# A decoder layer of Mamba, slot attention and a spiking MLP: Silu gate, x2 summed on TensorE, last scan chunk in halves, plain mixer residual

**Trace summary.** How to read it: one execution, slowest core, us unless ns; L and a number is a source line. 1 busy time by engine, 2 the same in 40 slices (tenths; PEclk the granted TensorE clock), 3 DMA queues, 4 the chain that set the end, 5 groups by cost and what they waited for, 6 DMA issues and landing times. The chain is left out here.

```text
span 1732.0 us, 16356 instructions
## 1 busy us (share of the span) xinstructions
PE 1365.4 (79%) x5480; PEld 802.3 (46%) x5480; DVE 1366.1 (79%) x1522; ACT 969.6 (56%) x1523; POOL 882.1 (51%) x440
## 2 busy tenths in 40 slices
PE   4464778777888789877898788886888788888787
PEld 1344444444455445554455445553455545554354
DVE  3899688977788897978887897888978898885335
ACT  2643565637674666727755566737756476653522
POOL 0566357644666265645665265654755356660100
PEclk9665887888998889997998889997999799999988
DMA  4733433315231442306322343216322253310000
GB/s 162 257 134 109 149 135 122 109 47 212 97 110 61 161 146 96 111 14 230 123 97 73 121 164 106 97 36 221 121 97 73 98 172 112 106 48 2 12 0 25
DMA packets 64875, 188.96 MB, mean 109 GB/s; under 512 B 6304, under 2 KB 22560, under 8 KB 64832
## 3 DMA queue, kind: packets, MB, share of 16 engines
q1 hardware_dynamic: 64832, 188.43, 31.3%
HBM read 183.62 MB, written 4.78 MB: 109 GB/s over the span
## 5 line engine op out<-in xcount | busy, mean ns | idle before, releaser
L488 POOL TENSOR_TENSOR reg_a<-reg_a,cb 128x1024 f32<-128x1024 f32 x256 | 603.0, 2366 | 382.0 <-DVE reg_a L1362 381.9
L1362 DVE TENSOR_TENSOR_SCAN reg_a<-reg_a,pb 128x1024 f32<-128x1024 f32 x256 | 584.9, 2285 | 15.5 <-ACT reg_a L1088 2.2
L740 PE MATMUL py<-ident,reg_a 128*128 128x128 f32 x2048 | 297.7, 295 | 121.8 <-POOL reg_a L488 121.8
L1088 ACT ACTIVATE reg_a<-dt,neg_a 128x511 f32<-128x511 f32 x512 | 335.3, 710 | 64.8 <-DVE reg_a L1362 64.1
L740 PEld LDWEIGHTS py<-ident,reg_a 128*128 128x128 f32 x2048 | 254.5, 152 | 227.3 <-POOL reg_a L488 171.3
L1353 DVE TENSOR_TENSOR pb<-bb,pb 128x1024 f32<-128x1024 f32 x256 | 314.6, 1229 | 23.5
L454 POOL TENSOR_TENSOR xs<-xs,hT 128x1024 f32<-128x1024 f32 x24 | 56.6, 2360 | 146.8 <-ACT xs L1015 146.8
L723 PE MATMUL pc<-w_pr,reg_m 128*128 128x256 f32 x384 | 102.1, 414 | 26.1 <-ACT reg_m L1024 25.2
L627 PE MATMUL px<-hT,whh 128*128 128x512 f32 x252 | 121.4, 604 | 0.0
L1007 ACT ACTIVATE xs<-px,half_b 128x512 f32<-128x512 f32 x63 | 41.0, 685 | 134.7 <-PE pb L632 85.2
L715 PE MATMUL pc<-x2T,w_fc 128*128 128x512 f32 x192 | 102.7, 661 | 6.7 <-DVE reg_y L1381 5.1
(11 more groups left out here) (245 smaller groups left out, 2365.8 us busy)
## 6 DMA issues: line engine op xcount, KB each, us to landing
bb<-bc_rows SPq DMA_DIRECT2D x256, 512.0 KB, 3.6
cb<-bc_rows SPq DMA_DIRECT2D x64, 512.0 KB, 5.9
xin<-x_in SPq DMA_DIRECT2D x9, 512.0 KB, 3.6
xs<-x_in SPq DMA_DIRECT2D x8, 512.0 KB, 3.5
x_out<-reg_m SPq DMA_DIRECT2D x5, 512.0 KB, 3.4
w_in<-w_inT_in SPq DMA_DIRECT2D x1, 1024.0 KB, 6.0
w_fc<-w_fcT_in SPq DMA_DIRECT2D x1, 1024.0 KB, 10.9
w_pr<-w_prT_in SPq DMA_DIRECT2D x1, 1024.0 KB, 13.1
```

The lines of the kernel that those rows point to most:

```text
L488: pool.tensor_tensor(h[:, g % HR], h[:, g % HR], cb[:, 2 * q:2 * q + 2], ALU.mult).then_inc(s["hc_done"], 1)
L740: mm = pe.matmul(py[:, cols_], h[:, g % HR, j, cols_], ident[:], is_transpose=True, start=(q == 0 and j == 0 and i2 == 0), stop=(q == PAIR ...
L1088: ins = act.activation(d_a[:, g % DR, j, 1:], dt[:, c, 1:], ACT.Exp, scale=neg_a[:, c * NS + n + j:c * NS + n + j + 1])
L1362: dve.tensor_tensor_scan(h2[:, g % HR], d_a2[:, g % DR], pb[:, 1:3, :].rearrange("p a t -> p (a t)"), 0.0, ALU.mult, ALU.add).then_inc(s[" ...
```

**Starting point.**

- time before: 1736.26 us, median of 3 runs (1735.0 to 1737.15)
- profiled execution: 1733.85 us, span 1732.0 us
- busy share of the span: TensorE 79%, VectorE 79%, ScalarE 56%, GpSimd 51%
- scans, VectorE, 256 of 1024 elements: 584.9 us busy, 2285 ns each
- multiplications ahead of the scans, VectorE, 256: 314.6 us busy, 1229 ns each
- multiplications by C, GpSimd, 256: 603.0 us busy, 2366 ns each

**Reference program.**

```python
# x: (8, 512, 256), ctx: (8, 64, 256), float32. layernorm has no weights outside the mixer.
def mixer(x):                                    # DIN 512, 16 states, conv of 4 taps
    u, z = split(layer_norm(x, ln_g, ln_b) @ W_in.T)
    u = silu(causal_conv(u, conv_w) + conv_b)
    dt_in, Bm, Cm = split(u @ W_x.T)             # 16, 16, 16
    dt = softplus(dt_in @ W_dt.T + dt_bias)
    h[t] = exp(dt * -exp(A_log)) * h[t-1] + dt * Bm * u      # per channel and state
    y = (sum_n h * Cm) + u * D
    return x + (y * silu(z)) @ W_out.T
def slots(s, ctx):                               # three rounds: normed attention over ctx, GRU cell
    for _ in range(3): s = gru(attend(rmsnorm(s), rmsnorm(ctx)), s)
    return s
def ffn(x):
    y = square(relu(x @ W_fc.T)) @ W_proj.T
    return sum_of_5_spike_steps(y) / 5
x = layernorm(x + mixer(x))                      # x1
x = layernorm(x + slots(x, ctx))                 # x2
x = layernorm(x + ffn(x))
```

**Patch.**

- u: ScalarE computes `Silu(u)` in place. Before, it computed `tanh(u/2)` and VectorE then `(tanh + 1) * u`; the halves folded into `w_x`, `D` are gone, `w_out` carries 0.25 (with the sz still doubled) and x is no longer doubled in the residual, whose norm uses `LN_EPS / 4`.
- x2: TensorE adds x1 into the bank of the transposed slots by four matmuls with the identity, and ScalarE copies the sum out. Before, VectorE added x1.
- The last chunk: the last group's multiplication by C is split between GpSimd (one state) and VectorE (the other), and the copy, the back transposes, the `D` term and the gate are done in halves, the gate by VectorE and not by GpSimd.
- The out projection of the four chunks is placed in the table (positions 32, 34, end); before, all followed the last position.
- The transposes and copies of x2 move from the end of a turn into positions 1 and 2 of the next.
- SyncE waits for the B and C rows to be in DRAM after the engines have met, and not before.
- Many positions in the table move by one to three.

```diff
-                      (28, ("cand_h", 2, 1), ("down", 1, 3)), (29, ("cand_x", 2, 0), ("cand_x", 2, 1), ("turn",)), (30, ("final", 0)),
-                      (31, ("u", 0), ("u", 1)), ("end", ("u", 2), ("u", 3), ("final", 2)))
+                      (22, ("up", 1, 2), ("up", 1, 3), ("down", 1, 0), ("down", 1, 1)), (24, ("colsum", 2), ("gate_h", 2, 1), ("spread", 2)),
...
+                      (26, ("gate_h", 2, 2), ("gate_h", 2, 3), ("gate_x", 2, 2), ("gate_x", 2, 3), ("cand_h", 2, 0), ("cand_h", 2, 1)),
+                      (27, ("down", 1, 2)), (28, ("cand_x", 2, 0), ("down", 1, 3)), (29, ("cand_x", 2, 1), ("turn",)),
+                      (30, ("final", 0), ("u", 0), ("u", 1)), (32, ("outp", 0)), (34, ("outp", 1), ("u", 2)),
+                      ("end", ("u", 3), ("outp", 2), ("outp", 3), ("xp",)))
...
-        at("dve", ("start", ("ctx", 0), ("spike", 0), ("ctx_norm",)), ("head", ("spike", 1), ("spike", 2), ("spike", 3), ("spike", 4), ("spike", 5)),
-                      (1, ("score", 0)), (("mid", 3), ("soft", 0)), (3, ("zed", 0), ("recol", 0)), (4, ("out_stats",), ("zed", 1), ("renorm", 0)),
+        at("dve", ("start", ("spike", 0), ("spike", 1), ("spike", 2)), ("head", ("ctx", 0), ("ctx_norm",), ("spike", 3), ("spike", 4), ("spike", 5)),
+                      (1, ("score", 0)), (("mid", 3), ("soft", 0)), (3, ("recol", 0)), (("mid", 4), ("zed", 0)), (4, ("out_stats",), ("renorm", 0)),
...
+                      (23, ("score", 2), ("next_stats",), ("soft", 2)), (24, ("recol", 2)), (("mid", 25), ("renorm", 2)), (25, ("down", 1, 1)),
+                      (("mid", 26), ("next_shift",)), (("mid", 28), ("hold", 2)), (28, ("down", 1, 3)), (30, ("final", 0)), (("mid", 32), ("conv", 0)),
+                      ("end", ("final", 1), ("conv", 2)))
...
@@ SyncE
-                sp_.wait_ge(s["bc_out"], 32)          # in keep_rows, ahead of the meeting
...
                 if mamba:
+                    sp_.wait_ge(s["bc_out"], 32)
+                    sp_.sem_clear(s["bc_out"])
...
@@ TensorE
-                                mm = pe.transpose(px[:, i2 // 2, o:o + P], hT[:, e, i2 * P:(i2 + 1) * P], ident[:])
+                                pe.matmul(px[:, i2 // 2, o:o + P], hT[:, e, i2 * P:(i2 + 1) * P], ident[:], is_transpose=True,
+                                          start=(i2 % 2 == 0 and e == 0), stop=False, skip_group_check=True)
+                        for i2 in range(TT):
+                            o = (i2 % 2) * E
+                            mm = pe.matmul(px[:, i2 // 2, o:o + E], ident[:], x1[:, i2], start=False, stop=True, skip_group_check=True)
...
@@ ScalarE
-                act.activation(uth[:, c % 2], u2[:, c], ACT.Tanh, scale=0.5).then_inc(s["uth_ready"], 1)
+                act.activation(u2[:, c], u2[:, c], ACT.Silu).then_inc(s["u_ready"], 1)
...
+                    act.activation(x2[:].rearrange("p i e -> p (i e)"), px[:].rearrange("p a t -> p (a t)"), ACT.Copy).then_inc(s["xs_done"], 1)
...
@@ VectorE
-                dve.scalar_tensor_tensor(u2[:, c], uth[:, c % 2], 1.0, u2[:, c], ALU.add, ALU.mult).then_inc(s["u_ready"], 1)
...
-                        dve.tensor_tensor(x2v, px[:].rearrange("p a t -> p (a t)"), x1[:].rearrange("p i e -> p (i e)"),
-                                          ALU.add).then_inc(s["xs_done"], 1)
...
+                        if g == GROUPS - 1:
+                            dve.wait_ge(s["scan_done"], GROUPS)
+                            dve.wait_ge(s[f"cb_in{PAIRS - 1}"], 16)
+                            dve.tensor_tensor(h[:, g % HR, 1], h[:, g % HR, 1], cb[:, 2 * PAIRS - 1], ALU.mult).then_inc(s["hc_last"], 1)
...
+                        if chunk_end(g) == DT - 1:
+                            c = DT - 1
+                            for half in range(2):
+                                at = slice(half * 2 * P, (half + 1) * 2 * P)
+                                dve.wait_ge(s["half_back"], half + 1)
+                                dve.scalar_tensor_tensor(yv[:, c, at], u2[:, c, at], col("D", c), back_bank[half][:, at], ALU.mult, ALU.add).then_inc(s["half_added"], 1)
+                            for half in range(2):
+                                at = slice(half * 2 * P, (half + 1) * 2 * P)
+                                dve.wait_ge(s["half_added"], half + 1)
+                                dve.tensor_tensor(yv[:, c, at], yv[:, c, at], sz[:, c, at], ALU.mult).then_inc(s["yz_last"], 1)
...
-                        dve.scalar_tensor_tensor(xres[:, i2], xres[:, i2], 2.0, op_bank(i2), ALU.mult, ALU.add).then_inc(s["res_done"], 1)
+                        dve.tensor_tensor(xres[:, i2], xres[:, i2], op_bank(i2), ALU.add).then_inc(s["res_done"], 1)
```

More of the change, by code:

```diff
@@ L290, in at @@
                 plan[(engine, position)] = steps
-        at("pe", ("head", ("load",), ("ctx", 1), ("ctx", 2), ("ctx", 3)), (1, ("norm", 0), ("gate_h", 0, 0)), (3, ("zed", 0)),
-                      (4, ("colsum", 0), ("zed", 1), ("gate_h", 0, 1), ("spread", 0), ("gate_x", 0, 0), ("gate_x", 0, 1), ("gate_h", 0, 2)),
+        at("pe", ("head", ("load",), ("ctx", 1), ("ctx", 2), ("ctx", 3), ("norm", 0)), (1, ("gate_h", 0, 0), ("x2t", 0), ("x2t", 1)),
+                      (3, ("colsum", 0), ("zed", 0)), (4, ("gate_h", 0, 1), ("zed", 1), ("spread", 0)),
+                      (5, ("gate_x", 0, 0), ("gate_x", 0, 1), ("gate_h", 0, 2)),
                       (6, ("gate_h", 0, 3), ("gate_x", 0, 2), ("gate_x", 0, 3), ("cand_h", 0, 0)), (7, ("zed", 2), ("cand_h", 0, 1)),
-                      (8, ("zed", 3), ("cand_x", 0, 0), ("cand_x", 0, 1)), (9, ("up", 0, 0)), (10, ("up", 0, 1)), (11, ("norm", 1)), (12, ("up", 0, 2)),
+                      (8, ("zed", 3), ("cand_x", 0, 0), ("cand_x", 0, 1)), (9, ("up", 0, 0)), (10, ("norm", 1), ("up", 0, 1)), (11, ("up", 0, 2)),
                       (13, ("up", 0, 3), ("gate_h", 1, 0)), (14, ("down", 0, 0), ("colsum", 1), ("gate_h", 1, 1), ("spread", 1)),
@@ L302, in decoder_layer @@
-                      (26, ("gate_h", 2, 2)), (27, ("gate_h", 2, 3), ("gate_x", 2, 2), ("gate_x", 2, 3), ("cand_h", 2, 0), ("down", 1, 2)),
-                      (28, ("cand_h", 2, 1), ("down", 1, 3)), (29, ("cand_x", 2, 0), ("cand_x", 2, 1), ("turn",)), (30, ("final", 0)),
-                      (31, ("u", 0), ("u", 1)), ("end", ("u", 2), ("u", 3), ("final", 2)))
+                      (17, ("down", 0, 3), ("cand_h", 1, 0), ("cand_h", 1, 1)), (18, ("cand_x", 1, 0)), (19, ("cand_x", 1, 1)),
+                      (20, ("up", 1, 0), ("up", 1, 1)), (21, ("norm", 2), ("gate_h", 2, 0)),
@@ L305, in decoder_layer @@
+                      ("end", ("u", 3), ("outp", 2), ("outp", 3), ("xp",)))
         at("act", ("start", ("ctx", 0)), ("head", ("load",), ("ctx", 1)), (0, ("sq", 0), ("ctx", 2), ("ctx", 3), ("rest",), ("norm", 0)),
[L306 removed]
+                      (1, ("sp_exp",), ("x2t", 0)), (2, ("weigh", 0), ("sp_ln",), ("x2t", 1)), (3, ("zed", 0)), (4, ("zed", 1)),
                       (5, ("gate_x", 0, 0), ("gate_x", 0, 1), ("reset", 0)), (6, ("gate_x", 0, 2), ("gate_x", 0, 3)), (7, ("zed", 2), ("keep", 0)),
[L308 removed]
@@ L309, in decoder_layer @@
[L309 to L312, removed]
@@ L322, in decoder_layer @@
-        at("pool", ("start", ("ctx", 0), ("spike", 0)), (3, ("dt", 1)), (4, ("out_stats",), ("dt", 2), ("dt", 3)), (6, ("keep", 0)), (8, ("cand", 0)),
-                      (17, ("keep", 1)), (18, ("cand", 1)), (24, ("next_stats",)), (27, ("keep", 2)), (28, ("cand", 2)), (33, ("final", 1)))
+                      (8, ("out_norm",), ("zed", 3), ("cand", 0)), (9, ("up", 0, 0)), (10, ("sq", 1), ("norm", 1), ("up", 0, 1)), (11, ("up", 0, 2)),
+                      (12, ("up", 0, 3)), (13, ("weigh", 1)), (15, ("gate_x", 1, 0), ("down", 0, 1)),
@@ new lines, in decoder_layer @@
+                      (16, ("gate_x", 1, 1), ("reset", 1), ("gate_x", 1, 2), ("gate_x", 1, 3), ("keep", 1)), (17, ("down", 0, 3)),
+                      (19, ("cand", 1), ("up", 1, 0)), (20, ("up", 1, 1), ("sq", 2), ("norm", 2)), (22, ("up", 1, 2)), (23, ("up", 1, 3)),
+                      (24, ("weigh", 2), ("keep_x2",)), (26, ("gate_x", 2, 0), ("gate_x", 2, 1), ("reset", 2), ("next_norm",)),
+                      (27, ("gate_x", 2, 2), ("gate_x", 2, 3)), (28, ("keep", 2)), (29, ("cand", 2), ("turn",)), (30, ("final", 0)),
@@ L324, in decoder_layer @@
+        at("pool", ("start", ("ctx", 0), ("spike", 0)), (3, ("dt", 1), ("dt", 2), ("dt", 3)), (5, ("out_stats",)), (6, ("keep", 0)), (8, ("cand", 0)),
+                      (17, ("keep", 1)), (18, ("cand", 1)), (22, ("next_stats",)), (28, ("keep", 2), ("cand", 2)), (30, ("final", 1)))
         SPIKE_STEPS = ("spike", "out_stats", "out_shift", "out_norm")
-        FFN_STEPS = ("up", "down", "keep_x2")
-        MAMBA_STEPS = ("next_stats", "next_shift", "next_norm", "turn", "u", "conv", "uth", "ugate", "sp_exp", "sp_ln", "dt", "rest", "zed")
+        FFN_STEPS = ("up", "down", "keep_x2", "x2t")
@@ L328, in reads_before @@
```

(116 more changed lines are left out.)

67 lines of the change are left out of this document (23 added, 44 removed).

**Estimate beforehand.** The prediction took VectorE to set the pace and the serial tail the turn's end: 28 us from seven turns plus 20 from eight, 48 us, less 1 or 2 in the drain, giving 1689 us, range 1662 to 1718.

**Outcome.** Faster: a run takes 2.2% less time than it did.

The new kernel takes 1697.78 us (median of 4 runs, 1696.32 to 1699.65) against 1736.62 us: a ratio of 0.978, with a 95% interval of 0.976 to 0.980. Its profiled span is 1697.8 us against 1732.0 us. Here are that page's line of busy times and one of its groups, the scans.

A forecast was written before the change was run, and what follows sets the result against it.

The forecast's parts named there:

- 28 us for the scan stages: Scan stage: shorter waits of VectorE save about 4 us in each of seven turns, 28 us in all.
- 20 for the turns' ends: From the last scan to the next turn's first matmul: 2.5 us saved in each of eight turns, 20 us.
- VectorE sets the pace.: Whole turn: VectorE carries the scans and their inputs and issues in order, so each wait delays every later scan.
- Two named waits that "should mostly go", 3 to 5 us a turn.: Scan stage: VectorE's waits for softmax weights (2.52 us) and candidate matmuls (2.55 us) mostly go, 3 to 5 us a turn.
- x1 added on TensorE, counted as zero.: Transposed slots: identity matmuls and ScalarE's copy add about 2 us, VectorE's 1.23 us addition goes; counted as zero.
- The end of the turn, 2 to 3 us.: Serial tail of 23.2 us after the last scan: 2 to 3 us shorter a turn, in eight turns.
- SyncE's wait for the rows of B and C: Turn's end: the round trip of B and C leaves the meeting; VectorE's norm then ends the turn, at about 1173.6.
- The Silu's own table load: Between convolution and x projection: part of the strongest way to slower, each turn 1 us longer, 1744 us; slower 0.04.
- The drain, "1 or 2 us".: End of the program: the transposes of x2 are now added there, taking 1 or 2 us off the gain.

**Why the time came out inside the range, and for another reason than the sum gave.**

The forecast was 1689 us, 1662 to 1718; the time is 1697.78 us. Direction and range were right, and much of the sum behind them was not. It had 28 us for the scan stages and 20 for the turns' ends; they gave 21.7 and 15.2. That these lie so near is luck, as most of the gain came through a wait that stood in neither term.

**The main cause.** One step of ScalarE stood too late. In the kernel before, ScalarE squared the fourth hidden block of the MLP at position 15 of its list, and TensorE needed it at position 14 of its own. TensorE waited 3.64 us, its down projection then took 3.55 us instead of 1.89, and VectorE waited 6.66 us for the column sums of the second slot round, with its scans behind. With that step alone moved to position 12 the kernel before takes 1703.35 us against 1735.37, 32 us less. With all new positions of the scan stage (up to 29) and nothing else it takes 1697.28 us, the whole gain. The forecast never named this wait; in sum it is the largest of VectorE's before, 41.0 us over seven occurrences.

**"VectorE sets the pace."** The forecast took VectorE as the engine whose work counts. That was wrong behind two places where the change takes work off it. In the kernel before, the product dt*u took 2.1 to 2.3 us twice a turn beside GpSimd's multiplication, and 0.67 us when placed directly behind the scan. Moving it took 20 us off VectorE's busy time and left the time at 1733.92 us against 1735.19: the waits behind it grew by 1.9 and 1.8 us. The chain of the slot rounds through TensorE and ScalarE sets the pace there.

**Two named waits that "should mostly go", 3 to 5 us a turn.** The wait for the softmax weights of round 3 fell only from 2.52 to 1.84 us. That for the second candidate matmul fell from 2.55 us to nothing, and a new one of 3.75 us for the MLP's second half came close behind it. Together that is 3.2 us less and 3.75 us more. The size of the term was near the 4.4 us by which the stage shrank, by accident.

**x1 added on TensorE, counted as zero.** The forecast set about 2 us of identity matmuls and copy against VectorE's addition of 1.23 us. The new chain costs the scan stage 1.9 us a turn: the last scan starts 156.5 us after the first, and 154.6 us with the new positions but without the rest of the change. VectorE's wait for x2 went from 2.14 to 4.97 us, as the identity matmuls (2.53 us) and ScalarE's copy (1.02 us) stand in the chain. For the whole turn the zero came out all the same: with x1 added by VectorE in the new kernel, the last scan starts 1.6 us earlier, the gap to the next turn grows by 1.7 us, and the time is 1698.87 us.

**The end of the turn, 2 to 3 us.** This was right in size: 34.5 us between stages became 32.3. About half of it is SyncE's wait for the rows of B and C, as the forecast had it: with that wait put back in the new kernel, the gap grows by 1.1 us. The time, 1697.69 us, stays, as the stages of its profiled execution were shorter. The gap also hangs on something that the forecast did not have. With x1 added by VectorE again it is 34.0 us, as eight matmuls of u's projection then run at a clock of 0.68 and not 1.00. The Silu's own table load, which the forecast named as a danger, does not lengthen the end of the turn: it takes 1.28 us between the copies of the last chunk and the first Silu, and the x projection waits for the second convolution anyway. The Trainium skill, "ScalarE: Activation LUTs", section "What ACT_TABLE_LOAD costs", gives about 1283 ns for the load, as here, and about 1380 ns more for a drain; here the load starts 0.01 us after the copy before it ends, and the Silu 0.02 us after the load, so the second part is not seen in this trace.

**The drain, "1 or 2 us".** From the last turn's last scan to the end the new kernel takes 4.2 us more (188.1 against 183.9), although the last turn's tail is shorter. Profiled executions of kernels with the same drain differ by up to 3.3 us here: 183.2 to 185.9 with the old drain, 188.1 to 191.4 with the new. In the new one the first matmul of round 1's norm comes 16.2 us after the first transposes and not 11.5: the x2 transposes stand ahead of the first MLP block, and everything of the slot rounds queues behind it.

**Why the rest adds to nothing.** Added to the new positions, the other parts (Silu, x2's sum on TensorE, the last chunk in halves, the out projection's places, SyncE's wait) take 2.1 us a turn from the gap, and give 2.2 us back in the stage and about 5 us at the end: 1697.78 against 1697.28 us. Without the new positions they cost 35 us (1770.0 against 1735.37). Two longer waits of VectorE are seen there: the copies of x2 at positions 1 and 2 hold z's gate (4.35 us where it was 2.16), and the chain to x2 is longer (5.73 us where it was 2.14). Which part costs how much of these 35 us was not separated, nor was the Silu tried alone.

**What to carry to other kernels.**

Where several engines follow fixed lists, look for inversions before counting work: a step that one engine has at position 15 and another waits for at 14 costs its wait, a slower matmul behind it, and the wait of everyone queued after it. Sort the waits of the pacing engine by size and follow the longest back to the step that stands too late. Here, 20 us of work taken off an engine that was 79% busy gave nothing, as its next wait was for another chain; the sign of that is that the wait behind grows by what was saved. And compare several turns before reading a difference of 1 or 2 us a turn: one list of instructions took 153.9 us in one turn and 159.5 in another.

**What the runs showed of the hardware that was not expected.**

- A TensorE that has waited can run slower just after: eight 128x256 matmuls took 3.55 us behind a wait of 3.64 us, and 1.89 us without it. In the kernel before, the view by windows gives the granted clock around that wait:

```profile
1053.80:1055.80 2.00, 2.00 (x11) 1.12 (x9) 2.00 (x1) 1.92 (x5) 0.65 (x1) 1.00 0.78 244
1055.80:1059.40 3.60, 0.01 (x1) 0.00 (x0) 1.52 (x3) 3.55 (x7) 2.36 (x1) 0.98 0.29 104
1059.40:1063.00 3.60, 3.54 (x9) 2.59 (x9) 0.00 (x0) 1.21 (x1) 0.00 (x0) 0.55 0.15 52
1063.00:1066.00 3.00, 3.00 (x16) 2.03 (x16) 1.94 (x3) 0.00 (x0) 0.00 (x0) 1.00 0.00 0
```

  TensorE is idle in the second stretch, and the clock is 0.55 in the third, near the lower of its levels, 1.2 GHz. This wait cost twice, 3.6 and 1.7 us. Not every wait does, at least not at once: in two turns of one execution a wait of 2.75 us was followed, four matmuls on, by sixteen that took 3.54 us in the one, and 1.91 us in the other. The Trainium skill, "TensorE: Matmul & The Clock Gate", section "Part 1: The HAM clock gate (the "warmup" mystery)", says that the clock follows how busy the array has been recently; the trace agrees.
- Saved time can be lost to that clock: giving the addition of x1 from TensorE and ScalarE back to VectorE made the chain 1.6 us shorter, and the next eight matmuls 1.7 us longer (5.39 against 3.70 us, clock 0.68 against 1.00). Three kernels that differ in such parts (the new one, the new one with x1 added by VectorE, and the one before with only the positions new) ended with turns of 191.1 to 191.2 us. Whether the clock holds them there or chance does was not settled; in one execution of the kernel with SyncE's wait back, the fourth to the seventh turn took 187.3 to 192.8 us.
- In the kernel before, VectorE's product of two SBUF operands took 2.11 to 2.32 us where GpSimd's multiplication had begun before it, and ended at most 0.6 us after GpSimd did; otherwise it took 0.67 to 0.70 us. In three places of the first turn it began just ahead of GpSimd, and there GpSimd took 2.7 us and not 2.4. The multiplication with one operand in PSUM took 1.23 us in either case. The Trainium skill, "SBUF — State Buffer", section "Who interferes with whom", says that a VectorE instruction with two SBUF inputs contends with a GpSimd instruction that reads SBUF, and that the order of issue decides which of them blocks; the trace agrees.
